# Moving the first pair's results and GpSimd's low one-hot products in the expert stage of a decoder layer

### Which function is being tuned?

```python
sim = jnp.einsum('pbnhd,hkpd->pbnhk', q, keys)
s, i = jax.lax.top_k(sim, k)                      # 8 of 32, for both halves of the key
all_scores = (sx[..., :, None] + sy[..., None, :]).reshape(b, n, h, k * k)
scores, pk = jax.lax.top_k(all_scores, k)         # 8 of the sums of the two lists
idx = jnp.take_along_axis(all_idx, pk, axis=-1)
o = jnp.einsum('bnd,bnhkd->bnhk', inputs, key_in[idx])
o = _gelu_exact(o) * jax.nn.softmax(scores, axis=-1)
out = jnp.einsum('bnhk,bnhkd->bnd', o, key_out[idx])
x = _layernorm(x + out, axis=-1)
```

### What was edited?

On GpSimd, the second pair's candidates are added up behind the two low one-hot products of the first pair instead of ahead of them. On TensorE, the results of the first pair's first half stand behind the turn of the second pair's indices and ahead of the second pair's first matmuls, instead of behind these. No instruction is added or taken away.

```diff
@@ gpsimd
-            for p in range(PAIRS):
+            for p in range(PAIRS - 1):
                 candidates(p)
-            for p in range(PAIRS - 1):
                 pool.wait_ge(s2["wlo_ok"], p + 1)
                 for h in range(2):
                     pool.wait_ge(s2["yhot_ok"], 2 * p + h + 1)
                     weighted(nc.gpsimd, p, h, ylo, wlo, s2["ylo_ok"])
+                candidates(p + 1)
                 pool.wait_ge(s2["gel_ok"], 4 * (p + 1))
                 pool.wait_ge(s2["ij_ok"], PAIRS)
                 gelu_weighted(p, 0)
@@ tensor
             weights(0, 0)
             weights(0, 1)
             turn(1)
+            pe.wait_ge(s2["g_ok"], 1)
+            results(0, 0)
             pe.wait_ge(s2["sim_ok"], 4)
             weights(1, 0)
-            pe.wait_ge(s2["g_ok"], 1)
-            results(0, 0)
             weights(1, 1)
```

### What does the profiler show before the change?

How to read it: one execution, slowest core, us unless ns; L and a number is a source line. 1 busy time by engine, 2 the same in 40 slices (tenths; PEclk the granted TensorE clock), 3 DMA queues, 4 the chain that set the end, 5 groups by cost and what they waited for, 6 DMA issues and landing times.

```text
span 399.2 us, 13419 instructions; the slowest of 8 cores (393.0 to 399.2 us)
## 1 busy us (share of the span) xinstructions
PE 326.8 (82%) x4815; PEld 203.8 (51%) x4815; DVE 331.9 (83%) x1123; ACT 266.0 (67%) x761; POOL 205.8 (52%) x593
## 2 busy tenths in 40 slices
PE   8699999999999999999999999999989720034284
PEld 3344555556555565556555565556576500034284
DVE  5168798999999999999999999997464599996936
ACT  3335799899998998899988998888832541013220
POOL 1112145566778668777777767867762210652021
PEclk9699999999999999999999999999986885555559
DMA  2974864565679544654455446520000200000001
GB/s 61 191 144 92 107 136 83 118 114 113 91 122 113 118 87 107 124 122 90 89 124 126 96 94 101 71 50 5 3 2 0 106 1 0 0 4 3 2 5 29
DMA packets 91817, 30.38 MB, mean 76 GB/s; under 512 B 76008, under 2 KB 91368, under 8 KB 91624
## 3 DMA queue, kind: packets, MB, share of 16 engines
q1 hardware_dynamic: 91608, 29.45, 38.7%
q10 hardware_dynamic: 144, 0.07, 0.1%
HBM read 11.94 MB, written 0.26 MB: 31 GB/s over the span
## 4 chain that ended last, share of the span: by engine, by line
PE 56%; ACT 13%; DVE 12%; issue 11%; POOL 4%; DMA 2%; SPq 1%; POOLq 0%; DVEq 0%; ACTq 0%
PE psum L1215 14%; PE psum L1164 9%; ACT qk_parts L559 5%; ACT p L613 5%; PE psum L1246 5%; PE psum L1176 4%; PE psum L1221 3%; PE psum L1333 3%; DVE nmax L805 3%; PE psum L1087 3%; PE psum L1277 3%; PE psum L1240 2%; DMA bias_t<-in_L_attn_b_proj 2%; PE psum L1342 2%; PE psum L1259 2%
## 5 line engine op out<-in xcount | busy, mean ns | idle before, releaser
L805 DVE TENSOR_REDUCE nmax<-psum 128x4 f32<-128x512 f32 x256 | 172.0, 677 | 9.3 <-PE psum L1215 7.9
L613 ACT ACTIVATE p<-psum 128x512 f32<-128x512 f32 x256 | 148.2, 611 | 15.0 <-PE psum L1221 13.9
L1215 PE MATMUL psum<-k,q 32*128 32x128 bf16 x1024 | 91.6, 215 | 8.4 <-ACT p L613 4.7
L1221 PE MATMUL psum<-q,k 32*128 32x128 bf16 x1024 | 94.1, 216 | 0.6 <-ACT p L613 0.5
L1215 PEld LDWEIGHTS psum<-k,q 32*128 32x128 bf16 x1024 | 55.8, 92 | 70.7 <-issue 35.1
L1164 PE MATMUL psum<-p,vp 128*32 128x256 f32 x1024 | 68.7, 385 | 0.2 <-ACT p L613 0.2
L1221 PEld LDWEIGHTS psum<-q,k 32*128 32x128 bf16 x1024 | 56.1, 92 | 3.6 <-ACT p L613 2.0
L482 POOL TENSOR_TENSOR qk_parts<-qk_rest,qk_parts 128x128 bf16<-128x128 f32 x32 | 14.6, 455 | 69.0 <-ACT qk_parts L559 69.0
L559 ACT ACTIVATE qk_parts<-psum 128x384 bf16<-128x384 f32 x64 | 27.9, 488 | 24.5 <-PE psum L1246 21.4
L1164 PEld LDWEIGHTS psum<-p,vp 128*32 128x32 f32 x1024 | 26.6, 109 | 18.1 <-ACT p L613 0.7
L1333 PE MATMUL psum<-yhi,xhot 64*64 64x16 f16 x384 | 11.6, 199 | 21.6 <-POOL ylo L268 12.5
(11 more groups left out here) (180 smaller groups left out, 736.6 us busy)
## 6 DMA issues: line engine op xcount, KB each, us to landing
xT_all<-in_xT SPq DMA_DIRECT2D x8, 256.0 KB, 4.2
x_all<-in_x SPq DMA_DIRECT2D x8, 256.0 KB, 3.8
cT_all<-in_ctxT SPq DMA_DIRECT2D x8, 240.0 KB, 3.4
c_all<-in_ctx SPq DMA_DIRECT2D x8, 240.0 KB, 3.6
wq_s<-in_L_ffn_w_q SPq DMA_DIRECT2D x16, 64.0 KB, 2.7
iota_t<-const_iota SPq DMA_DIRECT2D x1, 1024.0 KB, 4.5
gel<-in_L_ffn_key_in SPq DMA_DIRECT2D x4, 128.0 KB, 7.8
k<-qk_parts SPq DMA_TRANSPOSE x32, 3.3
```

The lines of the kernel that those rows point to most:

```text
L613: nc.scalar.activation(p32[:, k, :], st_bank[k % 2][:, :], ACT.Exp, scale=SCALE).then_inc(s1["exp_ok"], 1)
L805: nc.vector.tensor_reduce(nmax[b % 2][:, MC * k:MC * k + MC], s_bank[k % 2][:, :].rearrange("q (g k) -> q g k", g=MC), AX.X, ALU.max, nega ...
L1215: last_s = mm(s_bank[at % 2][:, cols], q4[scored % DEEP][rows, slot, :], k4[scored % DEEP][rows, slot, :], start=True, stop=True)
L1221: last_st = mm(st_bank[k % 2][:, cols], k4[b % DEEP][rows, slot, :], q4[b % DEEP][rows, slot, :], start=True, stop=True)
```

### What were the times without the change?

| | us |
|---|---|
| median of 3 runs | 403.58 (401.74 to 404.32) |
| the profiled execution, its own time | 401.0 |
| its span on the slowest core (core 3) | 399.2 |
| spans of the 8 cores | 393.0 to 399.2 |
| TensorE busy in the span | 326.8 (82%) |
| VectorE busy | 331.9 (83%) |
| ScalarE busy | 266.0 (67%) |
| GpSimd busy | 205.8 (52%) |

### Did it help?

New time over old: 0.9941, so faster.

| | before | after |
|---|---|---|
| median of 20 runs each, us | 401.92 (400.22 to 404.85) | 399.51 (398.38 to 402.18) |
| ratio, 95% interval | | 0.9941 (0.9921 to 0.9961) |
| span of the profiled execution, slowest core, us | 399.2 (core 3) | 399.9 (core 7) |
| GpSimd's first candidates start there at, us | 323.23 | 327.44 |

The change is worth 0.6%, 2.4 us. The two spans don't show it: the expert stage's first candidates on the slowest core started 4.2 us later in the second execution, behind an attention that the change leaves alone, and at 402.18 us that execution was the longest of its 20.

A forecast was written before the change was run, and what follows sets the result against it. It took a chain alternating between VectorE and TensorE to bound this stretch. GpSimd's 1.3 us and TensorE's 3.6 us make 4.9 us; less 2.5 us coming back, a net gain of 2.4 us: 401.2 us, range 398.8 to 404.2.

The forecast's parts named there:

- GpSimd's half: First pair's low products ahead of second pair's candidates: first matmuls and turn 1.3 us earlier, candidates costing 0 to 0.2 us.
- TensorE's half: First results moved into TensorE's idle gap after the second turn: 3.6 us off the chain.
- What comes back: On TensorE, later results slower after breaks in work, and instruction-issue gaps no longer covered: 2.5 us lost for both.
- The rival way: GpSimd's gelu product stalls behind VectorE's one-hots, results wait until about 378.5: about 407 us; slower by over 1%: 0.06.

### Why was the prediction right, and where its terms were off?

The prediction was 401.2 us from 403.58, a gain of 2.4 us or 0.6%; measured were 2.4 us, ratio 0.9941. The way there had the main mechanisms right, missed one, and had no term of the sum in its right size. The prediction put 1.3 us for GpSimd's half and 3.6 us for TensorE's, and took 2.5 us back. The eight cores' means are 0.7, 5.0 and 3.75 us, which leaves 2.0 us in the stretch from GpSimd's first candidates to the last row statistics (71.14 to 69.13 us). That the net came out is in part luck: the errors cancelled.

**The main cause.** The first pair's first results, 32 matmuls of 3.61 us, had stood between the second pair's matmuls; now they run in the 5.4 to 5.9 us in which TensorE waits for VectorE's one-hot rows. From the second turn to the start of the last weight matmuls it took 12.01 us instead of 17.05 (mean of eight cores). With this half alone the kernel took 0.9960 of the time before (interval 0.9931 to 0.9988). The rest is GpSimd's order: with that half alone it took 0.9975 (interval 0.9943 to 1.0007). The two multiply to 0.9935. Counted from GpSimd's first candidates, the last weight matmuls started at 61.2 us before, at 56.0 with TensorE's half alone, at 60.5 with GpSimd's half alone and at 55.4 with both. So TensorE's half takes off by far the more, and what comes back behind that point is its own as well: with it alone 13.9 us instead of 9.95 (13.3 on the four cores whose raised clock was 1.00 and not 0.81), with GpSimd's half alone 9.6. Which half brings more in the end isn't shown, as their intervals overlap.

**GpSimd's half: the size for one core was taken for all.** The prediction said that the low product would be held up behind VectorE's one-hot work as the candidates had been, that TensorE would start 1.3 us earlier, and that the candidates would arrive just in time, for 0 to 0.2 us. All three hold: the first low product took 7.84 us, the first weight matmuls started 28.47 us behind the first candidates instead of 29.77, and GpSimd's next product, which waits for the indices, moved by 0.03 us. But the turn, which it put 1.3 us earlier as well, moved by 0.7 us on the mean of the cores. On three of eight cores it had already waited for the indices and not for the matmuls, and now it does so on others too.

**TensorE's half: 3.6 us predicted, 5.0 us measured.** The term missed that the second pair's first matmuls would also get shorter, from 7.55 to 4.93 us: they had run dry of instructions twice, and now do so once. The chain of before, core 3, has the two gaps, and the last weight matmuls without one:

```profile
375.92 2.20 issue
378.12 1.89 PE psum L1333 x128
380.01 1.56 issue
385.47 2.96 PE psum L1328 x128
```

A load of the next instructions now starts 0.6 to 3.6 us ahead of the slow results on every core (core 7: 371.57 against 373.04), and 217 matmuls run behind these without a gap. That the one gap is gone because of this load is concluded from its place and not from a run of its own. It is not the clock of the second pair's first matmuls: on three cores it was at 0.50 there, on five it rose to 1.00, and they took 5.08 us and 4.84 us. It isn't the full 2.6 us either, as VectorE's last low product then sets the start of what follows (chain: `blo` ends 382.68, matmul 382.81).

**What comes back: 2.5 us predicted, 3.75 us measured.** From the start of the last weight matmuls to the last row statistics it took 13.70 us instead of 9.95. The prediction named both parts, the clock and the gaps that the slow results used to cover, in one estimate. Their causes:

- The last 128 weight matmuls took 4.75 us instead of 2.70. Part of it is an issue gap of 0.8 to 1.3 us behind the 88th: the load of the next instructions came 1 us after they had begun. Four matmuls of 16 columns, put in ahead of the moved results, brought that load in front of their start: no gap, 3.62 us, and the whole kernel 0.9884 of the time before (interval 0.9848 to 0.9919) instead of 0.9941. Four of 512 columns gave the same, 0.9880, so it is the place in the instruction stream and not the work.
- The rest is the clock, at 0.50 there on every core. Before the change TensorE had worked without a break from the results on, and on core 3 the clock was at 1.00 from 387.7 us, within those matmuls:

```profile
385.50:387.60 2.10, 2.10 (x86) 2.10 (x84) 0.00 (x0) 0.00 (x0) 0.00 (x0) 0.50 0.00 0
387.70:393.70 6.00, 6.00 (x140) 5.77 (x136) 4.69 (x14) 1.31 (x2) 0.00 (x0) 1.00 0.02 5
```

Now it was up for the second pair's first matmuls on five of eight cores and fell in the gap behind them (2.4 us on core 7). The last three results took 7.28 us instead of 5.44. With ten wide matmuls (512 columns, on zeros) among the second pair's first matmuls and four more ahead of the moved results, three cores held the clock to the end and took 5.49 us for the last three results.

In the runs with the gap taken out, results at 6.15 and 6.51 us also profit from work without a break, so gap and clock don't add up as two separate prices. What decides on which core the clock rises, and exactly when, stays open: with only the ten wide matmuls among the second pair's first, two cores had it up to the end and five never had it up in that stretch, though TensorE was busy by the records on all. Two of eight cores held it in that execution and three of eight in the one with fourteen; that is an observation of single executions and no rate.

The Trainium skill, Runtime: NRT & Kernel Launch, section Instruction fetch mechanics, says that an engine's instructions come in 16 KiB blocks of 256 and that the cost of crossing a block is "mostly hidden". The block size agrees with the trace: about 16 KB per load, and 128 matmuls with as many weight loads between two gaps. That it is hidden doesn't hold here, where matmuls of 16 columns use up a block in 1.9 us and then wait 1.6 to 2.2 us.

**The rival way.** The prediction feared that GpSimd's gelu product would be stalled behind VectorE's one-hots and hold the moved results up to about 378.5 us, for 407 us. The overlap came about on the cores with an early turn, and ended the other way: GpSimd's product kept its 2.34 us on every core, and it was VectorE's first one-hot that waited, 1.03 us instead of 0.60 on the slowest core. The trace of before already had this on a core with an early turn: there the product took 2.35 us although VectorE's first one-hot began 1.7 us after it. The Trainium skill, SBUF — State Buffer, section SBUF: two separate sides, states that where both engines need the port pair they share (VectorE for an instruction with two inputs in SBUF, as here), the one which starts first gets it for its whole instruction, and the other blocks. The trace agrees with it in this place: VectorE waited here, and where GpSimd's low product had only just started behind VectorE's row of one-hots (347.92 against 347.69 us), it was GpSimd that took 7.84 us for some 1.9 us of work. It was held there not for one instruction of VectorE but for a row of five, up to 353.9 us.

### What carries over to other kernels?

Work moved into a gap can bring more than its length, as here 5.0 us for 3.6 us, where a load of instructions falls ahead of it and is there when it is done. It brings less if it was what raised TensorE's clock or covered a gap behind it, here 3.75 us given back. So look at what ran under its cover, at both places. Where a stream of short matmuls shows issue gaps, mark the block loads against the waits: a few instructions in front can move a load to the right side of a wait, here worth 0.6% for four matmuls of no use. And count stretches within each core from a common event, since the start of the stage on the slowest core moved by 4 us between two executions with nothing changed ahead of it. Look at the granted clock of each core too before comparing such stretches: in three of these kernels' profiled executions it rose on some cores to 0.81 only.

### What was not expected of the hardware?

Four matmuls of 16 columns, eight instructions in all, made the changed kernel faster: 67.24 us instead of 69.13 from GpSimd's first candidates to the last row statistics, ratio to before 0.9884 instead of 0.9941. With the same instructions, the second pair's first 256 weight matmuls with ten of 512 columns among them took 7.0 us on two cores at the high clock and 10.6 us on five at the low one, in one and the same execution of the chip.
